# Recurrent step with h stationary in four column tiles, weights streamed, and gates turned back in 32x32 blocks

## The edit

In the layer stage the sides of the recurrent matmul are swapped. The three parts of h for one half of the contraction (128 rows, 6 columns) are stationary; the weights stream, 256 columns to a matmul. The 1024 gate columns are spread over four tiles of 32 array columns, which write partitions 0, 32, 64 and 96 of the PSUM bank, so a step has 24 matmuls (2 halves, 3 parts of the weights, 4 tiles), all of which wait for the third part of h. VectorE then transposes the bank's first 256 columns in 32x32 blocks into SBUF (gate_turn), beside the input's share of the gates, which GpSimd copies there for 5 steps at a time (seed); the sum runs over the 3 parts and that share. The matmul that put the input's share into PSUM every 10 steps goes. The split of h is by truncation: the upper half of a float32 word is read as bf16 in place, so one operation makes h, one the rest and one the third part; h_hi and h_second go. In the first stage the operands stay as they were, the new split is used too, and the input's share is put into PSUM for 10 steps at a time.

```diff
+RING = 2 * TILE
+SEED = GROUP // 2
+QUAD = 32
+QUADS = P // QUAD
...
-        self.h32 = sb("h32", [P, HC])
-        self.hrest = sb("hrest", [P, HC])
-        self.hp = sb("hp", [P, KT, PARTS, BATCH], BF16)
-        self.hist = sb("hist", [P, SEQ + PAD, HC])
+        self.hist = sb("hist", [P, RING, KT, PARTS, BATCH])
         self.gates_done, self.gates_summed, self.gates_act = sem("gates_done"), sem("gates_summed"), sem("gates_act")
-        self.out_done, self.out_summed, self.out_act = sem("out_done"), sem("out_summed"), sem("out_act")
+        self.out_done, self.out_summed, self.gates_turned = sem("out_done"), sem("out_summed"), sem("gates_turned")
...
+    def word(self, t, q):
+
+        return self.hist[:, t % RING, :, q, :]
+
+    def top(self, t, q):
+
+        return self.hist[:, t % RING, :, q, :].bitcast(BF16)[:, :, 1:2 * BATCH:2]
+
+    def parts(self, t, k, n=PARTS):
+
+        return self.hist[:, t % RING, k, 0:n, :].rearrange("p q b -> p (q b)").bitcast(BF16)[:, 1:2 * n * BATCH:2]
+
+    def on_pe(self, nc, pe, t, g, go, ident, xw):
+        r, w = t % GROUP, PARTS * BATCH
+
+        def column(m, n):
+            bank, at = (go, r * KT + m) if m < KT else (g, r * (GM - KT) + m - KT)
+            return bank[:, at * w:at * w + n]
...
+        if r == 0:
+            n = min(GROUP, LEAD - t)
+            if t >= 2 * GROUP:
+                pe.wait_ge(self.out_summed, t - GROUP)
+            for bank, lo, hi in ((g, KT, GM), (go, 0, KT)):
+                nc.tensor.matmul(bank[:, 0:n * (hi - lo) * w].rearrange("p (s m q b) -> p s m q b", m=hi - lo, q=PARTS, b=BATCH)[:, :, :, 0, :],
+                                 ident[:, :], xw[:, t:t + n, lo * BATCH:hi * BATCH].rearrange("p s (m b) -> p s m b", b=BATCH),
+                                 start=True, stop=False, skip_group_check=True)
+
+        pe.wait_ge(self.h_full, t + 1)
         for m in self.LATER:
-            bk = go if m < KT else g
...
-    def pe_inputs(self, nc, pe, t, g, ident, xw):
-
-        pe.wait_ge(self.gates_summed, t)
-        return nc.tensor.matmul(g[:, 0:GROUP * XWC].rearrange("p (n q b) -> p n q b", q=PARTS, b=BATCH)[:, :, 0, :], ident[:, :],
-                                xw.rearrange("p s (m b) -> p (s m) b", b=BATCH), start=True, stop=False, skip_group_check=True)
-
-    def pe_first(self, nc, pe, t, g):
-        pe.wait_ge(self.h_hi, t + 1)
-        for m in range(GM):
-            for k in range(KT):
-                nc.tensor.matmul(g[:, m * PARTS * BATCH:m * PARTS * BATCH + BATCH], self.whp[:, 2, k, m * P:(m + 1) * P],
-                                 self.hp[:, k, 0, :], start=False, stop=False, skip_group_check=True)
-    def pe_rest(self, nc, pe, t, g):
...
+    def pe_step(self, nc, pe, t, g):
+
         pe.wait_ge(self.h_parts, t + 1)
-        for m in range(GM):
-            for p in (1, 0):
-                for k in range(KT):
-                    last = nc.tensor.matmul(g[:, m * PARTS * BATCH:(m + 1) * PARTS * BATCH], self.whp[:, p, k, m * P:(m + 1) * P],
-                                            self.hp[:, k, :, :].rearrange("p a b -> p (a b)"), start=False, stop=(m == GM - 1),
-                                            skip_group_check=True)
+        w = self.whp[:, :, :, :].rearrange("p q k (m j c) -> p q k j m c", j=QUADS, c=QUAD)
+        for k in range(KT):
+            for p in range(PARTS):
+                for j in range(QUADS):
+                    last = nc.tensor.matmul(g[j * QUAD:j * QUAD + PARTS * BATCH, 0:GM * QUAD].rearrange("p (m c) -> p m c", c=QUAD),
+                                            self.parts(t - 1, k), w[:, p, k, j, :, :], start=(k == 0 and p == 0),
+                                            stop=(k == KT - 1 and p == PARTS - 1), skip_group_check=True)
         last.then_inc(self.out_done, 1)
...
-    def dve_sum(self, nc, dve, t, g):
+    def dve_turn(self, nc, dve, t, g, rows):
         dve.wait_ge(self.out_done, t + 1)
+        nc.vector.transpose(rows[:, :, BATCH:BATCH + QUAD], g[:, 0:GM * QUAD].rearrange("p (m c) -> p m c", c=QUAD)).then_inc(self.gates_turned, 1)
+
+    def dve_sum(self, nc, dve, t, rows):
+        dve.wait_ge(self.gates_turned, t - LEAD + 1)
         nc.vector.tensor_reduce(self.gsum[:, :].rearrange("p (m b) -> p m b", b=BATCH),
-                                g[:, 0:XWC].rearrange("p (m q b) -> p m b q", q=PARTS, b=BATCH), AX_X, ALU.add).then_inc(self.gates_summed, 1)
+                                rows[:, :, 0:BATCH + PARTS * BATCH].rearrange("p m (q b) -> p m b q", b=BATCH), AX_X, ALU.add).then_inc(self.gates_summed, 1)
...
-    def dve_hi(self, nc, dve, t):
+    def dve_full(self, nc, dve, t):
         dve.wait_ge(self.cell_tanh, t + 1)
-        nc.vector.scalar_tensor_tensor(self.hp[:, :, 0, :], pairs(self.state[:, 0:HC]), 1.0, pairs(self.tcell[:, :]),
-                                       ALU.add, ALU.mult).then_inc(self.h_hi, 1)
-
-    def dve_full(self, nc, dve, t):
-        nc.vector.scalar_tensor_tensor(self.full(t), self.state[:, 0:HC], 1.0, self.tcell[:, :], ALU.add, ALU.mult).then_inc(self.h_chain, 1)
-
-    def dve_second(self, nc, dve, t):
-        dve.wait_ge(self.h_chain, 2 * t + 1)
-        nc.vector.tensor_tensor(self.hp[:, :, 1, :], pairs(self.full(t)), self.hp[:, :, 0, :], ALU.subtract).then_inc(self.h_chain, 1)
+        nc.vector.scalar_tensor_tensor(self.word(t, 0), pairs(self.state[:, 0:HC]), 1.0, pairs(self.tcell[:, :]), ALU.add, ALU.mult).then_inc(self.h_full, 1)
 
     def dve_rest(self, nc, dve, t):
-        nc.vector.tensor_tensor(pairs(self.hrest[:, :]), pairs(self.full(t)), self.hp[:, :, 0, :], ALU.subtract).then_inc(self.h_rest, 1)
+        dve.wait_ge(self.h_full, t + 2)
+        nc.vector.tensor_tensor(self.word(t, 1), self.word(t, 0), self.top(t, 0), ALU.subtract).then_inc(self.h_rest, 1)
 
     def dve_third(self, nc, dve, t):
         dve.wait_ge(self.h_rest, t + 1)
-        nc.vector.tensor_tensor(self.hp[:, :, 2, :], pairs(self.hrest[:, :]), self.hp[:, :, 1, :], ALU.subtract).then_inc(self.h_parts, 1)
+        nc.vector.tensor_tensor(self.word(t, 2), self.word(t, 1), self.top(t, 1), ALU.subtract).then_inc(self.h_parts, 1)
...
-        def at_step(t):
-            r = (t - LEAD) % GROUP
-            return gates[:, r * XWC:(r + 1) * XWC]
+        def rows_of(t):
+            n = t - LEAD
+            return turns[:, n // SEED % 3, n % SEED, :, :]
...
+            def seed(n):
+
+                g, at = n * SEED // GROUP, n * SEED % GROUP
+                if g >= GROUPS:
+                    return
+                if at == 0:
+                    pool.wait_ge(xw_in[g % XBUF], g // XBUF * 16 + 16)
+                if n >= 3:
+                    pool.wait_ge(lstm.gates_summed, LEAD + (n - 2) * SEED)
+                nc.gpsimd.tensor_copy(turns[:, n % 3, :, :, 0:BATCH],
+                                      xw32[:, g % XBUF, at:at + SEED, :].rearrange("p s (m b) -> p s m b", b=BATCH)).then_inc(xw_taken, 1)
...
+                def seeds(lo, hi):
+                    for t in range(steps.first + lo, min(steps.first + hi, steps.first + steps.n)):
+                        if t - LEAD >= SEED and (t - LEAD) % SEED == 0:
+                            seed((t - LEAD) // SEED + 2)
...
-                def h0_part():
-                    t, i = steps.next("h0_part")
+                def recur():
+                    t, i = steps.next("recur")
                     if t is not None:
-                        if (t - LEAD) % GROUP == 0:
-                            n = (t - LEAD) // GROUP
-                            pe.wait_ge(xw_in[n % XBUF], n // XBUF * 16 + 16)
-                            lstm.pe_inputs(nc, pe, t, gates, ident, xw32[:, n % XBUF, :, :]).then_inc(xw_taken, 1)
-                        lstm.pe_first(nc, pe, t, at_step(t))
-
-                def h_parts():
-                    t, i = steps.next("h_parts")
-                    if t is not None:
-                        lstm.pe_rest(nc, pe, t, at_step(t))
+                        lstm.pe_step(nc, pe, t, gates)
...
                     scores(x, 0)
-                    h0_part()
-                    h_parts()
+                    recur()
                     qkv(y, 0, 1)
                     qkv(y, 0, 0)
                     qkv(y, 1, 1)
                     qkv(y, 1, 0)
-                    h0_part()
-                    h_parts()
+                    recur()
                     turn_p(x, 0)
...
-                dve.wait_ge(lstm.h_chain, 2 * (c * TILE + TILE))
+                dve.wait_ge(lstm.h_full, c * TILE + TILE + 1)
+                t0 = c * TILE % RING
                 for k in range(KT):
-                    x_in.inc(nc.vector.tensor_scalar(own(xa, b, k), lstm.hist[:, bass.ds(c * TILE, TILE), k * BATCH + b], 0.5, None, ALU.mult))
+                    x_in.inc(nc.vector.tensor_scalar(own(xa, b, k), lstm.hist[:, t0:t0 + TILE, k, 0, b], 0.5, None, ALU.mult))
...
+                def gate_turn():
+                    t, i = steps.next("gate_turn")
```

(111 more changed lines are left out.)

64 lines of the change are left out of this document (12 added, 52 removed).

## What the kernel has to compute

```python
def step(carry, xw_t):                 # LSTM, 1024 steps, one after the other
    prev_h, prev_c = carry             # [2, 256]
    a = xw_t + prev_h @ Wh             # Wh is [256, 1024]
    i, f, o = sigmoid(a[:, :H]), sigmoid(a[:, H:2*H]), sigmoid(a[:, 2*H:3*H])
    g = tanh(a[:, 3*H:])
    next_c = f * prev_c + i * g
    next_h = o * tanh(next_c)
    return (next_h, next_c), next_h

for i in range(6):                     # x: [2, 1024, 256]
    x = attn_layer(shift_tokens(x), Wqkv[i], ...) + x   # 16 heads of 64, windows of 64
    x = ffn_layer(shift_tokens(x), W1[i], W2[i], ...) + x
out = x_input + x
```

## Where the time went without the edit

| what | us |
|---|---|
| median of three runs | 4597.19 |
| span of the profiled execution | 4594.5 |
| TensorE matmul busy (share of the span) | 4503.6 (98%) |
| VectorE busy | 2990.6 (65%) |
| ScalarE busy | 2845.8 (62%) |
| GpSimd busy | 1568.6 (34%) |
| first matmul of the woven steps starts at | 454.6 |
| last matmul of the woven steps starts at | 4152.8 |

### Its profile

One profiled execution on the slowest core, in us unless ns is written; L12 is line 12 of the kernel. 1 busy time (PEld: TensorE's weight loads), 2 busy tenths in 40 slices (PEclk: granted clock), 3 DMA queues, 4 the chain that ended last, 5 costly groups with the idle time before them and its releaser, 6 DMA issues.

```text
span 4594.5 us, 187731 instructions
## 1 busy us (share of the span) xinstructions
PE 4503.6 (98%) x78168; PEld 3745.5 (82%) x78168; DVE 2990.6 (65%) x13077; ACT 2845.8 (62%) x8600; POOL 1568.6 (34%) x1979
## 2 busy tenths in 40 slices
PE   9998999999999999999999999999999999999997
PEld 8996888888888888888888888888888888886666
DVE  4444766667666666666666667676676766766554
ACT  2232666666666666666666666666666666667665
POOL 0001333333333333333333333333333433334442
PEclk5555999999999999999999999999999999999999
DMA  4000332432332333243233333334323323334341
GB/s 172 30 21 28 102 94 90 128 102 89 122 100 87 111 112 94 90 136 93 88 123 97 93 111 110 95 95 131 94 89 124 103 85 114 108 96 136 104 137 54
DMA packets 313782, 458.13 MB, mean 100 GB/s; under 512 B 213489, under 2 KB 241393, under 8 KB 299633
## 3 DMA queue, kind: packets, MB, share of 16 engines
q1 hardware_dynamic: 312944, 446.26, 31.4%
HBM read 380.01 MB, written 66.19 MB: 97 GB/s over the span
## 4 chain that ended last, share of the span: by engine, by line
PE 80%; issue 3%; POOL 3%; ACT 2%; DVE 2%; POOLq 0%; DVEq 0%; ACTq 0%
PE mm L936 20%; PE gates L197 15%; PE gates L189 7%; PE st L1038 6%; PE st L965 4%; PE pt L1065 4%; PE dd L995 4%; PE pt L979 4%; PE dd L1038 3%; PE tt L948 3%; PE st L1015 3%; PE st L1007 3%; PE pt L1073 2%; ACT pr L1260 1%; POOL kn L809 1%
## 5 line engine op out<-in xcount | busy, mean ns | idle before, releaser
L936 PE MATMUL mm<-wqkv,xa 128*128 128x512 f32 x2304 | 1132.7, 608 | 0.2 <-DVE xa L1438 0.2
L197 PE MATMUL gates<-hp,whp 128*128 128x6 bf16 x28672 | 844.0, 165 | 0.0
L801 POOL TENSOR_TENSOR turned<-raw,rotl 128x256 f32<-128x256 f32 x768 | 593.8, 788 | 730.7 <-ACT raw L1209 443.5
L197 PEld LDWEIGHTS gates<-hp,whp 128*128 128x128 bf16 x28672 | 780.4, 96 | 5.0
L1260 ACT ACTIVATE pr<-st,nb,qn 128x128 f32<-128x128 f32 x1536 | 685.1, 459 | 15.0 <-DVE nb L1514 9.9
L189 PEld LDWEIGHTS gates<-hp,whp 128*128 128x128 bf16 x14336 | 478.6, 96 | 156.8 <-issue 123.5
L936 PEld LDWEIGHTS mm<-wqkv,xa 128*128 128x128 f32 x2304 | 385.2, 190 | 243.0 <-issue 235.6
L204 ACT ACTIVATE state<-gsum 128x16 f32<-128x16 f32 x896 | 195.8, 219 | 576.5 <-DVE gsum L212 572.5
L212 DVE TENSOR_REDUCE gsum<-gates 128x16 f32<-128x48 f32 x896 | 183.8, 205 | 527.6 <-PE gates L197 527.2
L809 POOL TENSOR_TENSOR qn<-ss,power 128x8 f32<-128x8 f32 x192 | 325.6, 1696 | 566.3 <-DVE ss L1485 566.3
L189 PE MATMUL gates<-hp,whp 128*128 128x2 bf16 x14336 | 487.1, 163 | 0.0
(11 more groups left out here) (121 smaller groups left out, 9125.7 us busy)
## 6 DMA issues: line engine op xcount, KB each, us to landing
wqkv<-in_Wqkv SPq DMA_DIRECT2D x288, 512.0 KB, 4.4
w<-in_W SPq DMA_DIRECT2D x48, 1408.0 KB, 6.3
wo<-in_Wo SPq DMA_DIRECT2D x48, 1024.0 KB, 4.8
w<-in_W SPq DMA_DIRECT2D x48, 768.0 KB, 4.5
kT<-k_windows SPq DMA_DIRECT2D x96, 256.0 KB, 5.4
va<-v_windows SPq DMA_DIRECT2D x96, 256.0 KB, 5.4
k_windows<-kT SPq DMA_DIRECT2D x96, 256.0 KB, 4.0
v_windows<-vb SPq DMA_DIRECT2D x96, 256.0 KB, 4.5
```

What stands on the lines that cost most here:

```text
L197: last = nc.tensor.matmul(g[:, m * PARTS * BATCH:(m + 1) * PARTS * BATCH], self.whp[:, p, k, m * P:(m + 1) * P], self.hp[:, k, :, :].rearr ...
L801: ins = nc.gpsimd.tensor_tensor(dst[:, :, a, :], src[:, :, 1 - a, :], tab[:, :, a, :].broadcast_to([P, 8, HALF]), ALU.mult)
L936: ins = nc.tensor.matmul(mm[c % 2][:, :], shifted(xa, y.b, k), wqkv[:, c, k, :], start=(k == 1), stop=(k == 0))
```

## Expected

The prediction took TensorE to set the pace in the layer stage, with something else becoming the limit after the change. It summed 4597 - 450 + 220 = 4367 us and predicted 4365 us, range 4190 to 4520 us.

## On the chip

The kernel now needs 4.3% less time.

With the change the kernel takes 4401.61 us (median of four runs, 4401.09 to 4402.11) against 4597.67 us (median of four runs of the kernel before); the ratio is 0.9573, 95% interval 0.956 to 0.9587. It is faster by 196 us.

A forecast was written before the change was run, and what follows sets the result against it.

The forecast's parts named there:

- 450 us gained on TensorE: Layer stage: TensorE gains about 0.5 us a step, 450 us over 896 steps if nothing else became the limit.
- 220 us given back: Layer stage: longer way of h through VectorE and its own layer work return about half, 0.25 us a step.
- TensorE set the pace before: Layer stage: TensorE holds 80% of the chain, the recurrent matmuls alone 22%.
- a woven step of 1.20 us on TensorE: Layer stage: one step's TensorE time falls from 1.20 us to 0.82 us at most, 0.65 us if loads hide well.
- The price of 0.034 us a matmul: Layer stage: 256 bf16 columns in a quarter array priced like the scores' 128 float32 columns through 64x64 tiles.
- The rival that the tiles take turns: Layer stage: four tiles run in turn, 3.3 us a step, about 6450 us; chance of slower 0.08.
- a longer loop of h: Layer stage: a transpose adds about 0.42 us, the split returns perhaps 0.15 us; all matmuls wait for the third part.
- a VectorE that is still busy: Layer stage: where VectorE idles only 0.27 us for the gates, faster gates find it still at layer work.
- The first stage, taken to change by a few microseconds: First stage: it keeps its matmuls and changes by a few microseconds.

## Afterwards

### Why the prediction came out right, and where its terms were off

The forecast was 4365 us, from 450 us gained on TensorE and 220 us given back; measured were 4401.61 us, 196 us less than before. Of these 148 us come from the woven steps, where TensorE gained 425 us and 277 us were given back, and 48 us from the first stage, which the forecast had left as it was. Direction and size held. By term:

- **TensorE set the pace before: right.** With half the columns taken out of two of VectorE's layer operations, the kernel before stayed at 4596 us (ratio 1.0), so VectorE's work did not count there.
- **The main cause, a woven step of 1.20 us on TensorE that would shrink to 0.65 to 0.82 us: right.** It takes 0.76 us, and with the matmul for the input's share, which left TensorE, the gain is 425 us over 896 steps (450 forecast). It comes from the four column tiles being fed in rotation: four matmuls start within 0.010 us of each other, and the next four 0.109 us later; with the same 24 matmuls ordered tile after tile the step took 1.42 us and the kernel 4932.5 us, slower than before. The price of 0.034 us a matmul was borrowed from float32 matmuls on 64x64 tiles, another shape; that 0.76 / 24 = 0.032 us came so close to it is partly luck. The Trainium skill, TensorEngine Tiling (Array Packing), section Performance Considerations, advises to swap the stationary and the streaming side and to tile columns four times when the streamed side is narrow; the trace agrees, with 0.76 against 1.20 us.
- **The rival that the tiles take turns, at 3.3 us a step, did not happen**, and its price was too high: even with the matmuls ordered tile after tile a step took 1.42 us.
- **Some 220 us given back: right in kind, too small.** The woven steps became 148 us shorter, so 277 us of the 425 were given back, 0.31 us a step where 0.25 were forecast. The reasons named were a longer loop of h (turn added, no early matmuls) and a VectorE that is still busy. Both are there: the way from VectorE's first operation on the gates to the end of the third part of h grew from 2.46 to 2.76 us on average (means of 601 and 623 steps; the forecast put it at 0.27 us longer). But they share the loss with others. By place in the slot about 100 us stand ahead of the three of its eleven steps where TensorE waits longest for h, 74 us ahead of the other eight, 88 us are waits for the layer's own results, and 20 us lie elsewhere. With TensorE taking two of the three parts of h, a loop shorter by one operation, the kernel became only 25 us faster; with two of VectorE's layer operations on half their columns, only 23 us; with both, 53 us: when one wait ahead of TensorE goes, the next takes over, for h, for the scaled weights, for the residual, for ScalarE's copies. The limit went from one full queue to many short waits across three engines.
- **A cost that the sum had not: entering the column tiles.** When h was ready 0.51 us ahead, the four transposes before a woven step still took 0.58 us from their start to the step's, where it was 0.49 us before the change. With both the loop shortened and VectorE's operations halved, h stood ready 0.2 to 1.1 us ahead in eight of the slot's eleven places, and each still showed 0.09 to 0.12 us more. Those eight come to 0.81 us a slot, 66 of the 277 us; behind the 128x64 products no such cost showed. The Trainium skill, TensorEngine Tiling (Array Packing), section Tiling Modes, says that changing the mode drains the engine. The trace shows a cost of that kind behind the full-width matmuls and none behind the 128x64 ones; nothing was run to separate a drain from another cause.
- **The first stage, taken to change by a few microseconds: wrong.** It became 48 us shorter. The step overlooked was that TensorE's queue was full there (239.6 of 240 us busy between 60 and 300 us): two float32 matmuls in every step, for the input's share, stood ahead of the recurrent ones, and the change makes them once in 10 steps. With those put back in every step 40 of the 48 us returned. The other 8 us come from the shorter split of h, in the last 23 steps of the stage, where TensorE was not full: a step there took 2.92 us before and 2.59 us with the new split and those matmuls put back, 23 x 0.33 = 7.6 us. The split counts for the 40 us too: at 2.92 us the old loop of h stood just behind TensorE's 2.99 us a step, so without the shorter split a step could not have come down to 2.60 us.

So the total came within 37 us partly by luck, because errors leaned against each other: TensorE gained 25 us less than forecast and 57 us more were given back, while the first stage gained 48 us that were not in the sum.

### What to carry to other kernels

Where TensorE loads a block of weights for a few moving columns (here 48 loads a step, for 2 or 6 columns each), swapping the sides and rotating through four column tiles can shorten the step, but the order of the tiles is what gains: tile after tile it lost. Once the busiest engine's queue gets room, add up from its timeline, group by group, what each of its pieces now waits for; a loss that is spread over many waits will not come back by removing one. A stage whose leading engine shows no idle time has matmuls on the path even when their data are ready long before; what taking them out can give ends at the next loop, which can be read in a stretch of the same stage where that engine is not full (here 2.92 us a step against 2.99).

### What the runs showed of the hardware that was not expected

- Going from full-width float32 matmuls to the column tiles costs about 0.1 us even when the data are ready (0.58 against 0.49 us to the start of the step); from the 128x64 products it cost nothing (1.08 us before, and 1.08 us with the change once TensorE took two of the three parts of h and did not wait there).
- A bf16 matmul of 256 columns starts 0.109 us after the one before it on the same column tile. In rotation four tiles start within 0.010 us and 24 matmuls take 0.76 us; tile after tile they take 1.42 us, not four times as much, because two or three still start together.
- A VectorE operation of 0.20 us between two dependent ones moved the second by 0.02 us only: it started 0.37 us after the first, where the second had started 0.48 us after it, and its record overlaps the ends of both neighbours. Put behind the second instead, it made the kernel 27 us slower. VectorE's busy time rose by 26 us for 896 of them (3232.1 to 3258.6 us) with the operation between the two, and the kernel's time not at all (4400.11 against 4401.61 us).
